# A two-layer decoder kernel: the first layer's cross attention with plain fp32 scores in units of four heads, the second layer's units on two row and output groups

## What was changed

In layer 0's cross attention q and k are projected once, in the order of the heads, to [128, 256] per sequence; k is spread to four masked copies, one for each head within a block of 32 rows, and the scores are plain fp32 matmuls with 32 rows and 512 columns (two heads each). A unit is four heads, in two row groups with a score bank each; the four probabilities are transposed into two banks, of which VectorE copies one and ScalarE the other; the weightings alternate between two output groups. Units fall from 32 to 16. The mask's load is issued first, the context's last; the weights of the q and k projections are a quarter of the former size, and the layer norm is applied before the wait for the loads. In layer 1 the units still have four heads, now two in each of two row groups, with two score matmuls of half the former width in two banks (self attention had two of that width before, in one row group), two pairs of score banks in place of three banks, weightings alternating between two output groups, and the last projection and the reciprocals in each sequence's own bank.

```diff
-        self.cross0 = tensors(("c0_w_qk", "c0_wv", "c0_bias_qk", "c0_bias_v", "c0_minus_low", "c0_mask_col"))
+        self.cross0 = tensors(("c0_mask_col", "head_rows8", "c0_bias_qk", "c0_w_qk", "c0_wv", "c0_bias_v"))
         self.cross0_mask = s.sb("c0_mask", [P, B, D])
...
     def load_cross0(self, sp):
+        sp.dma_start(self.cross0_mask[:], self.dram["c0_mask"].partition_broadcast(P)).then_inc(self.cross0_loaded, 16)
         self.load(sp, self.cross0, self.cross0_loaded)
         sp.dma_start(self.ctx[:, :, :], self.dram["ctx_2048"].rearrange("b t d -> t b d")).then_inc(self.cross0_loaded, 16)
-        sp.dma_start(self.cross0_mask[:], self.dram["c0_mask"].partition_broadcast(P)).then_inc(self.cross0_loaded, 16)
         self.cross0_all = 16 * (len(self.cross0) + 2)
...
-    HEADS, HD, S = 16, 8, D
-    PER_TILE = 4
-    TILES = HEADS // PER_TILE
+    HD, S = 8, D
+    BLOCKS = P // 32
+    PER_BLOCK = 32 // HD
+    HEADS = BLOCKS * PER_BLOCK
+    UNIT_HEADS = 4
     BIG = 1.0e6
     STRIDE = 32 + HD
 
-    UNITS = [(n, tt, pair, group) for n in range(B) for tt in range(2) for pair in range(TILES // 2) for group in range(PER_TILE)]
+    UNITS = [(n, tt, pair, first) for n in range(B) for tt in range(2) for pair in range(BLOCKS // 2) for first in range(0, PER_BLOCK, 2)]
     NU = len(UNITS)
     PER_SAMPLE = NU // B
     Q, K = 0, 1
-
-    CUTS = [(0, Q), (0, K), (1, K), (1, Q)]
     scale = float(HD) ** -0.5
+
+    def heads_of(pair, first):
+
+        return [(2 * a + i, 2 * pair + a, first + i) for i in range(2) for a in range(2)]
+
     with ExitStack() as st:
...
-        parts = s.sb("parts", [P, B, 2, TILES, D], F32R)
+        probs_more = probs_more.rearrange("p (i d) -> p i d", i=UNIT_HEADS)
+        probs = [s.sb("probs", [P, UNIT_HEADS, S]), probs_more]
+        qT = s.sb("qT", [P, B, D])
+        k_spread = s.sb("k_spread", [P, B, PER_BLOCK, S])
...
-        p_q1, p_av, p_recip = [g.banks[0], g.banks[1]], [g.banks[2], g.banks[1]], g.banks[0]
...
+        p_q, p_k, p_v = g.banks[0], g.banks[6], g.banks[7]
+        p_scores, p_turned = [[g.banks[3], g.banks[4]], [g.banks[5], g.banks[0]]], [g.banks[6], g.banks[7]]
+        p_av = [g.banks[1], g.banks[2]]
+
+        def half_of(u, a):
+
+            return probsT[:, u % 2, 2 * a:2 * a + 2], p_turned[a][:, :].rearrange("p (h c t) -> p h c t", h=2, c=2)
...
-                def mask_tile(cut, tile):
...
+                def spread_k(n):
+                    dve.wait_ge(rows_made, n + 1)
+                    if n == 0:
+                        dve.wait_ge(kv_psum, 1)
+                    dve.scalar_tensor_tensor(k_spread[:, n], bcast(p_k[:, n * D:(n + 1) * D], 1, PER_BLOCK),
+                                             w.cross0["c0_bias_qk"][:, K:K + 1], head_mask[:, n], ALU.add, ALU.mult).then_inc(k_done, 1)
+
+                def mask_q(n):
+                    dve.wait_ge(q_psum, 1)
+                    dve.scalar_tensor_tensor(qT[:, n, :], p_q[:, n * D:(n + 1) * D], w.cross0["c0_bias_qk"][:, Q:Q + 1],
+                                             mask_scale[:, n, :], ALU.add, ALU.mult).then_inc(q_done, 1)
 
                 def negate(u):
 
...
                     dve.wait_ge(scored, u + 1)
                     if u % PER_SAMPLE == 0:
                         dve.wait_ge(add_made, n + 1)
-                    for h in range(2):
+                    for i in range(UNIT_HEADS):
                         ins = dve.tensor_tensor_reduce(
-                            probs[:, u % 3, h], p_scores[u % 3][:, h * S:(h + 1) * S], add_mask[:, n, tt, :],
-                            -1.0, 3.0e38, ALU.add, ALU.min, low[:, u % 3, h:h + 1])
+                            probs[u % 2][:, i], p_scores[u % 2][i // 2][:, i % 2 * S:(i % 2 + 1) * S], add_mask[:, n, tt, :],
+                            -1.0, 3.0e38, ALU.add, ALU.min, low[:, u % 2, i:i + 1])
                     ins.then_inc(negated, 1)
 
                 def copy_out(u):
-                    dve.wait_ge(turned, u + 1)
+                    dve.wait_ge(turned, 2 * u + 1)
                     if u >= 2:
                         dve.wait_ge(weighed, u - 1)
-                    dve.tensor_copy(probsT[:, u % 2], p_turned[u % 2][:, :].rearrange("p (h c t) -> p h c t", h=2, c=2))\
-                       .then_inc(turned_out, 1)
+                    dve.tensor_copy(*half_of(u, 0)).then_inc(out_by_dve, 1)
...
                 norm.statistics(dve)
                 dve.memset(minus_big[:, :], -BIG).then_inc(consts_made, 1)
+                norm.apply(dve, xn, normed)
                 dve.wait_ge(w.cross0_loaded, w.cross0_all)
                 dve.tensor_scalar(mask_big[:, :, :], w.cross0["c0_mask_col"][:, :, :], BIG, None, ALU.mult).then_inc(consts_made, 1)
                 dve.tensor_scalar(mask_scale[:, :, :], w.cross0_mask[:, :, :], scale, None, ALU.mult).then_inc(consts_made, 1)
-                norm.apply(dve, xn, normed)
                 dve.wait_ge(consts_made, 3)
-                mask_all(0)
...
+                spread_k(0)
+                for n in range(B):
+                    mask_q(n)
+                spread_k(1)
+                for step in range(NU + 4):
                     if step < NU:
                         negate(step)
-                    if 2 <= step < NU + 2:
...
+                    if 1 <= step < NU + 1:
+                        copy_out(step - 1)
                     for n in range(B):
-                        if step == (n + 1) * PER_SAMPLE + 1:
+                        if step == (n + 1) * PER_SAMPLE:
                             widen(n)
-                        if step == (n + 1) * PER_SAMPLE + 5:
+                        if step == (n + 1) * PER_SAMPLE + 3:
                             add_out(n)
                 dve.wait_ge(added, B)
 
             @block.scalar
             def _(act):
-                def high(cut):
...
+                def head_rows(n):
+                    for k in range(PER_BLOCK):
+                        ins = act.activation(head_mask[:, n, k, :], w.cross0_mask[:, n, :], ACT.Copy, scale=w.cross0["head_rows8"][:, k:k + 1])
+                    ins.then_inc(rows_made, 1)
...
+                def exps(u):
+                    n, tt, pair, first = UNITS[u]
+                    act.wait_ge(negated, u + 1)
+                    for i, j, k in heads_of(pair, first):
+                        head = PER_BLOCK * j + k
+                        ins = act.activation(probs[u % 2][:, i], probs[u % 2][:, i], ACT.Exp, bias=low[:, u % 2, i:i + 1],
+                                             scale=-1.0, accum_out=sums[:, n, tt, head:head + 1])
+                    ins.then_inc(expd, 1)
+
+                def copy_out(u):
+                    act.wait_ge(turned, 2 * u + 2)
+                    if u >= 2:
+                        act.wait_ge(weighed, u - 1)
+                    act.copy(*half_of(u, 1)).then_inc(out_by_act, 1)
...
                 act.wait_ge(w.cross0_loaded, w.cross0_all)
+                head_rows(0)
                 act.wait_ge(consts_made, 3)
                 add_masks(0)
-                high(0)
-                high(1)
-                act.wait_ge(projected, V_AFTER)
+                head_rows(1)
+                act.wait_ge(kv_psum, 1)
                 act.wait_ge(v_zero, 1)
                 values(0)
-                high(2)
                 values(1)
                 add_masks(1)
-                for step in range(NU + 4):
+                for step in range(NU + 3):
                     if step < NU:
-                        n, tt, pair, group = UNITS[step]
...
+                        exps(step)
+                    if 1 <= step < NU + 1:
+                        copy_out(step - 1)
                     for n in range(B):
-                        if step == (n + 1) * PER_SAMPLE + 3:
+                        if step == (n + 1) * PER_SAMPLE + 2:
                             turn_out_recip(n)
 
             @block.tensor
             def _(pe):
-                def project(n, x):
-                    src = (xn, w.ctx)[x][:, n, :]
-                    for tile in range(TILES):
-                        ins = pe.matmul(p_cut[n, x][tile // 2][:, tile % 2 * D:(tile % 2 + 1) * D], w.cross0["c0_w_qk"][:, x, tile, :], src,
+                def scores(u):
+                    n, tt, pair, first = UNITS[u]
+                    if u % PER_SAMPLE == 0:
+                        pe.wait_ge(q_done, n + 1)
+                        pe.wait_ge(k_done, n + 1)
+                    if u == 0:
+                        pe.wait_ge(q_done, B)
+                    if u >= 2:
+                        pe.wait_ge(negated, u - 1)
+                    for a in range(2):
+                        rows = slice(32 * (2 * pair + a), 32 * (2 * pair + a) + 32)
+                        ins = pe.matmul(p_scores[u % 2][a][:, :], qT[rows, n, tt * P:(tt + 1) * P], k_spread[rows, n, first:first + 2, :],
                                         start=True, stop=True)
```

(135 more changed lines are left out.)

106 lines of the change are left out of this document (24 added, 82 removed).

## What the kernel has to compute

```python
# layer 0, cross attention: 128 positions t and 256 channels; the attention is over CHANNELS:
# target, source are [128 (size), 256], 16 heads of 8 rows, masks m_t (1 for all here) and m_s
q = (Wq @ xn + bq) * m_t            # [128, 256], row 8h..8h+7 is head h
k = (Wk @ ctx + bk) * m_s
v = (Wv @ ctx + bv) * m_s
p_h = softmax(q_h.T @ k_h / sqrt(8) - 1e6 * (1 - mask), axis=-1)   # [256, 256] per head
x = x + (v_h @ p_h.T) * m_t

# layer 1: causal self attention, 16 heads of 16, and cross attention, 32 query heads of 8
# with 8 key/value heads; scores [128, 128] per head
p_h = softmax(q_h @ k_h.T * hd**-0.5 + mask); x = x + concat(p_h @ v_h) @ Wo + bo
```

## Where the time went without the edit

| | |
|---|---|
| median of 3 runs | 1012.01 us |
| span of the profiled core | 1009.6 us |
| layer 0 attention, until | 592 us |
| layer 0 cross attention (block start to last residual) | 595 to 720 us |
| layer 0 feed-forward | to 770 us |
| layer 1 self attention (scores from 789 us) | to 824 us |
| layer 1 cross attention (scores from 836 us) | to 894 us |
| PE busy / DVE / ACT, whole span | 74% / 64% / 30% |

### One profiled run, no edit

How to read it: one execution, slowest core, us unless ns; L and a number is a source line. 1 busy time by engine, 2 the same in 40 slices (tenths; PEclk the granted TensorE clock), 3 DMA queues, 4 the chain that set the end, 5 groups by cost and what they waited for, 6 DMA issues and landing times. The chain is left out here.

```text
span 1009.6 us, 11557 instructions; the slowest of 8 cores (998.0 to 1009.6 us)
## 1 busy us (share of the span) xinstructions
PE 743.6 (74%) x3538; PEld 562.3 (56%) x3538; DVE 650.7 (64%) x1744; ACT 298.8 (30%) x836; POOL 366.9 (36%) x497
## 2 busy tenths in 40 slices
PE   5877787236778777767765545999797888938998
PEld 4666565224666665656552234666586554526776
DVE  1999999948788888888886915655312543623222
ACT  2655445411222222222222403534210414501110
POOL 0566656674566556666551632800000010000000
PEclk9978888555555555555555887555698676967999
DMA  4232222042222221222211029000390000000000
GB/s 105 80 86 80 69 69 69 8 140 63 53 51 54 53 53 42 54 52 52 47 31 60 1 58 232 1 1 1 108 330 1 1 1 0 1 20 0 1 1 11
DMA packets 22472, 53.99 MB, mean 53 GB/s; under 512 B 6117, under 2 KB 9703, under 8 KB 21480
## 3 DMA queue, kind: packets, MB, share of 16 engines
q1 hardware_dynamic: 22410, 53.25, 20.1%
HBM read 51.93 MB, written 1.44 MB: 53 GB/s over the span
## 5 line engine op out<-in xcount | busy, mean ns | idle before, releaser
L991 PEld LDWEIGHTS bank<-a_dots,a_pastT 16*128 16x128 f32 (+6 forms) x448 | 102.9, 325 | 15.5 <-issue 11.6
L484 DVE SCALAR_TENSOR_TENSOR a_acc<-a_raw,a_scalars,a_acc 128x256 f32<-128x256 f32 x144 | 108.8, 808 | 1.2
L991 PE MATMUL bank<-a_dots,a_pastT 16*128 16x32 f32 (+6 forms) x448 | 108.7, 393 | 0.0
L930 PE MATMUL bank<-a_xnT,a_wbuf 128*128 128x256 f32 x384 | 97.2, 416 | 2.0 <-ACT a_xnT L816 2.0
L930 PEld LDWEIGHTS bank<-a_xnT,a_wbuf 128*128 128x128 f32 x384 | 81.2, 215 | 15.1 <-ACT a_xnT L816 2.4
L984 PE MATMUL bank<-g_ident,a_past 128*128 128x128 f32 x224 | 57.9, 427 | 26.3 <-ACT a_past L862 26.3
L956 PE MATMUL bank<-g_ident,a_xnT 128*64 128x128 f32 (+1 forms) x64 | 25.3, 448 | 64.5 <-DVE a_xnT L577 64.3
L714 POOL TENSOR_TENSOR a_xnT<-a_xnT,a_raw 128x64 f32<-128x64 f32 (+2 forms) x48 | 21.8, 454 | 111.4 <-PE bank L968 111.4
L984 PEld LDWEIGHTS bank<-g_ident,a_past 128*128 128x128 f32 x224 | 45.3, 228 | 28.9 <-ACT a_past L862 28.3
L968 PE MATMUL bank<-a_acc,a_xn 64*128 64x128 f32 (+1 forms) x128 | 49.7, 499 | 15.0 <-ACT a_xn L853 14.5
L569 DVE TENSOR_TENSOR a_beta<-a_beta 128x48 f32<-128x48 f32 (+2 forms) x192 | 54.6, 284 | 6.6
(11 more groups left out here) (291 smaller groups left out, 1830.8 us busy)
## 6 DMA issues: line engine op xcount, KB each, us to landing
a_rows<-near_groups SPq DMA_DIRECT2D x64, 256.0 KB, 4.6
a_wbuf<-in_a_w SPq DMA_DIRECT2D x16, 641.0 KB, 5.4
w_moe_gate<-in_e_wg SPq DMA_DIRECT2D x1, 3584.0 KB, 15.1
w_moe_up<-in_e_wu SPq DMA_DIRECT2D x1, 3584.0 KB, 25.4
g_moe_down<-in_e_wd SPq DMA_DIRECT2D x1, 3584.0 KB, 33.3
a_sums<-in_m_codes SPq DMA_DIRECT2D x16, 192.0 KB, 3.3
w_moe_gate<-in_m_scales SPq DMA_DIRECT2D x24, 128.0 KB, 7.3
a_dots<-in_a_wo SPq DMA_DIRECT2D x1, 2048.0 KB, 9.4
```

The costliest lines, as they stand in the source:

```text
L484: ins = dve.scalar_tensor_tensor(acc[p][:, c], raw[p][:, c, :, j:j + T], scalar(h, 4 * c + j), acc[p][:, c], ALU.mult, ALU.add)
L930: ins = pe.matmul(o, lhsT, xnT[:, c, :], start=(c == 0), stop=(c == KT - 1))
L991: ins = pe.matmul(p_y0[:, h * 2 * CH:(h + 1) * 2 * CH], pastT[0:k, q % 2, i, :], dots[0:k, b, h, :, k:k + CH], start=True, stop=True)
```

## Timing with the edit

The edit saved 4.1% of the run time.

| | before | after |
|---|---|---|
| median | 1011.31 us (4 runs) | 967.48 us (4 runs) |
| ratio | | 0.9589, 95% interval 0.9557 to 0.9621 |
| span of the profiled core | 1009.6 us | 965.2 us |

The account below looks back on a forecast made before the run. TensorE was taken to set the pace where the change acts. Setup 12, loop 24 and second layer 16 sum to 52 us, 1012 to 960; with stalls between fewer buffers 964 us, range 943 to 1005.

Parts of the forecast that it names:

- setup: Before the first cross attention's first transpose: 4 us less waiting for loads and 8 us less after it, 12 us.
- loop of the first cross attention: Three units slow, thirteen at about 3.5 us once the clock rises: some 65 us, 24 less.
- second layer: Scores and weightings shrink to near half by overlap, until VectorE and ScalarE set the pace: 16 us for 24 units.
- row groups would overlap: First cross attention's loop: two 512-column score matmuls on different row groups overlap; about 6.2 us a unit at half clock.
- The prediction's own way to a slower kernel: First cross attention: row groups serial, clock low; unit 8.4 us, loop 134, kernel about 1034 us; slower given 0.08.

## Afterwards

### Why the prediction was right, and which step of it was wrong

The prediction was 964 us for a measured 967.5, so the time was right, and in part by luck: of its three terms (setup, loop of the first cross attention, second layer) one came out 2 us too large, one 8 too small and one 12 too large, and the errors partly cancelled.

**The main cause.** 41.5 of the 44.4 us between the two profiles come from the first layer's cross attention. In it TensorE sets the pace, before and after. For the same four heads TensorE needs slightly more time at the same clock than before: two old units took 5.54 us, a new one takes 5.76 (626.46 to 632.22 us). Its scores take 2.01 us, from the start of their run to the next, where those of two old units took 1.44, and its transposes and weightings 3.75 where they took 4.10. The gain is the clock. The old loop stayed at a granted clock of 0.5 on all eight cores; the new one was granted 1.00 about 17 us after its first scores, and from then on a unit took 3.2 us. The test is the run with units of two heads in place of four. It kept plain fp32 and both overlaps (score matmuls on two groups of 32 rows of TensorE side by side, and weightings on two groups of output columns). The clock stayed at half through the loop on seven of eight cores, and the kernel took 1008.8 us, hardly less than the 1011 before. So plain fp32 and the overlaps are not enough; what brought the clock is the length of the runs, matmuls of one kind in a row (two score matmuls of 512 columns, eight transposes, eight weightings). Whether long runs with the old number format would do as well is not shown: no run kept fp32r scores in units of four heads.

**The overlap.** The prediction said that row groups would overlap as output groups did, so that two score matmuls of 512 columns would take the time of one. Measured at half clock: 2.08 us for two, 2.07 for one before. With all four heads in one row and one output group the two took 3.78 us and the kernel 992.7, 25 us more; the clock rose there too. The Trainium skill says in "TensorEngine Tiling (Array Packing)", Key Properties, that tiles work independently and can run their loads and matmuls in parallel; the trace agrees, with 2.08 us on two row groups and 3.78 on one.

**Setup, forecast 12 us, measured 9.6.** The wait for the loads fell from 14.2 to 10.6 us (forecast 4 less, 3.6 measured), and the way from the loads to the first transpose from 22.5 to 16.5 us (forecast 8 less, 6.0 measured). Of the second, 7.0 us less lie before the first scores (17.7 to 10.6 us) and 1.0 us more behind them (4.8 to 5.8; on six other cores 3.7 to 5.8), where the first transpose now waits for four heads' maxima and exponentials and not two. The 3.6 us are mostly the profiled core's own: over the eight cores the wait was 7.9 to 14.2 us before, this core's the longest, and 7.2 to 10.6 after, with medians of 9.4 and 8.7. So that term is not shown, although its number came out near.

**Loop, forecast 24 us, measured 31.9** (first transpose to the first instruction of the next stage: 92.7 to 60.8 us). The mechanism, a slow start and then full clock, was right; the term was undersized, and mainly by its slow part. Three units of 6.2 us were counted for it, 18.6 us; measured are 11.5 from the first transpose to the rise (622.59 to 634.11 us), since 5.8 of the 17 us before the rise had passed ahead of the first transpose. The part at full clock, to the loop's last matmul, took 43.7 us for 45.5 forecast: 3.5 us a unit was an allowance for stalls, and a unit took 3.2, with at most 0.16 us of idle TensorE for the copies out of PSUM, while the loop's end waited longer.

**Second layer, forecast 16 us, measured 3.5 for self and cross attention together** (-5.4 and +1.4, with 0.5 us more after them). By the medians of the eight cores it is 3.2, from -9.0 and +5.8. This is the step that failed. The prediction shrank each run of TensorE by the overlap, which happened (3.2 us a unit at half clock, before 4.9), and then took it for granted that the clock would rise as before. It didn't: with the old units, whose scores and weightings on one group took 2.07 and 1.92 us a run at half clock, the clock rose 13 us after the first scores on seven cores and 23 us after them on the profiled one; with the new ones it stayed at 0.50 through the whole loop of 50 us on every core. So 2.63 us a unit at full clock became 3.2 at half. The cross attention got 5.8 us slower on the seven cores, 79.4 to 79.9 us before and 85.4 to 85.8 after, and was about as long as before only on the one whose clock had risen late. With the old units put back in layer 1 alone the kernel took 970.8 us, and the clock rose there again. The self attention of layer 1 stood at half clock for most of its eight units on most cores, before and after, and there the shorter runs paid.

The prediction's own way to a slower kernel, row groups one after the other at half clock, was put at 1034 us; its terms (12 us less in setup, 45 more in the loop, at most 6 less in the second layer) give 1039 or more.

What the clock would have been worth was measured as well. With the score matmuls and transposes issued twice in only the first three units of the second cross attention, which adds work and leaves the program's waits as they are, the clock that the stage enters with was not lost, a unit took 1.78 us, and the kernel 949.3 us in one run. With all units doubled it took 955.6, with all but the first three doubled 965.6: there the clock fell first and the longer runs won it back. So single runs of this length hold a full clock, but did not win it back in 50 us on any core once it was lost, and it is lost between the first scores and the first transposes, where TensorE waits for the first maxima and exponentials. The doubling shortened these waits (from 1.2 to 1.4 us together to 0.84) and added matmuls around them, and no run tells which of the two keeps the clock. It is not that they never can: in the run with two-head units in the first layer, which have the same runs, one core of eight was granted 1.00 after 61 us. The Trainium skill says in "TensorE: Matmul & The Clock Gate", Loop structure matters more than you think, that the loop nest decides whether matmuls stay warm; the runs agree, by 967.5 against 1008.8 us for the same matmuls in units of four and of two heads, but the same loop body ran at either clock too, at 1.78 and 3.2 us a unit.

Left open: what the new order of the loads and the smaller projection weights bring (one DMA less in size, the same number of them), and whether anything beyond the 0.7 us between the medians. No run separates them.

### What to carry to other kernels

Making TensorE's runs shorter by overlap can cost what it saves: look at the granted clock of the stretch before and after, as a unit at 0.5 was 1.8 to 1.9 times as long here (5.76 us against 3.2, 4.9 against 2.63, 3.2 against 1.78). Where a loop of short runs follows a stage that ran at full clock, look at the first units: filling the loop's start with work, even with repeated matmuls, took 20 us off the second cross attention on every core and 18 off the kernel, in one run. A new loop should be costed at both clocks; the two sums were 5.76 and 3.2 us a unit here, and the decision hung on which of them applied. And a stage should be read on all cores: the profiled one was the exception here in two of them.

### What was not expected of the hardware

- TensorE was busy all the time by the records in loops that never got a full clock (20.00 of 20.00 us before, 40.00 of 40.00 in the second cross attention after). A busy share of 100% did not tell the clock.
- The same short runs stood at half clock for 50 us in one kernel and at full for 30 us in another; what differed was only what the engine did in the first 10 us after the stage's first scores.
- More work made the kernel faster: with doubled scores and transposes in 16 units it took 12 us less than without, in one run, and the second cross attention some 10 us less on every core.
- Runs of 128x128 transposes in fp32 made up a third of TensorE's time in the changed first loop, and it still got the full clock (eight in 1.06 us, 1.97 at half).
